# Attention keys transposed on chip, values spread through DRAM, and eight sequences' P-transposed by V in one step

## The chip, the cores and the metric

The kernel runs on one core of one Trainium2 chip. The metric is the device time of one execution in microseconds. The engines are TensorE (PE, with its weight loads as PEld), VectorE (DVE), ScalarE (ACT), GpSimd (POOL) and SyncE (SP); SP, ACT and POOL also issue DMAs, each from its own queue, in program order.

## The reference, cut to what matters

All tensors are float32. There are 32 sequences of 32 tokens of 512 features.

```python
y = x @ W.T + b + 2.0 * (x @ lora_A[slot[b]]) @ lora_B[slot[b]]       # per sequence
q = (y @ Wq) -> 32 heads of 16;  k, v = (y @ Wk), (y @ Wv) -> 8 groups of 16
q, k = rope(q), rope(k)                                               # halves of 8 exchanged, cos and sin tables
P = softmax(causal(q k^T) / 4)                                        # 32 x 32 per head and sequence
x1 = x + (P v, heads joined) @ Wo
z = x1 @ W2.T + 0.5 * (x1 @ A2[label[b]]) @ Bw.T                      # per sequence
out = x1 + sum over the top 2 of 4 experts of gate * 4.0 * (z @ A_e.T) @ B_e.T
```

## The kernel before, in words

The 32 sequences are worked in G = 4 groups of SEQ = 8 sequences (256 tokens, the 256 columns of most products). The product of two float32 matrices is made of three single-pass products of high and low parts (`mm3`: high by high, high by low, low by high), so each of the four big projections (`y_base`, `q_pair` and `q_tile`, `kv_tile`, `project`) consists of 256-column matmuls in threes; ACT makes the high parts (`x_high`, `y_high`, `wq_high`, `ctx_high` and so on) and DVE the low parts (`x_low`, `y_low`, `ctx_low`). Small products (`scores`, `context`, `p_transposes`, `v_spread`, `mid_logits`, `adapter_in`, `y_adapter`) are float32 and appear as two records each in the trace.

Nothing is scheduled by the machine. Each engine has one hand-written list of steps, from which it works in strict order, and steps wait for each other by counting semaphores. The list of PE interleaves the four groups: while the softmax of one group passes through DVE, POOL and ACT, PE works the projections of the next one. The PSUM banks are `FR` (two, for y and q), `SMALL`, `SC` (two, for scores), `YB`, `ZB`, `XB`.

For one group g the steps that the change touches run as follows. `kv_tile(g, 0)` and `kv_tile(g, 1)` put k and v, features on partitions and tokens on columns, into `SMALL`. ACT copies both (`kv_copy`) and makes a copy of k with its halves exchanged in four quarter copies (`k_swap`); POOL multiplies by the tables (`k_times_cos`, `k_times_sin`), adds (`k_sum`) and writes four masked copies of k side by side (`k_blocks(g, r)` into `Kbd`), one for each half r of the eight sequences. `v_spread` on PE, 32 matmuls with a selection matrix, puts v with tokens on partitions into `SMALL` again, and `v_copy` on ACT takes it to `Vbd`. `scores(g, r)` multiplies q by `Kbd` on two halves of the rows of the array. `mask`, `top` and `sums` on DVE, `shift` and `norm` on POOL and `exp` on ACT are the softmax, in four tiles j per group. `p_transposes(g, j)` turns one of them, `pt_copy` takes it to `PT`, and `context(g, r)` multiplies four sequences' `PT` by `Vbd`: 16 matmuls of 64 rows by 32 columns of the array, four column strips in turn, the row half alternating with the strip. `ctx_high` and `ctx_low` split the result and `project` (for group 3 `project_rows` and `project_cols`) multiplies by Wo; `residual` adds x. Then the feed-forward: `mid_logits` with each sequence's folded weights `RS`, `gate_rank`, `gate_weigh`, `gate_rows` on DVE, `mid_transpose`, `mgT_copy`, `mgT_low`, `delta`, and `finish` on DVE, which adds `x1` to the delta, before `store_tile`.

SP's list holds most loads. `next_slots(g)` fetches a group's adapters: 16 DMAs, each with a register load ahead of it. `load_labels(g)` copies eight folded weights into `RS` once `mid_logits(g - 1)` has read the last ones. `load_x(g)` fetches x; for g = 3 it waits until the residual of group 0 has released the buffer. At the start ACT and POOL issue some of the loads too: `load_w`, `load_wq`, and four of the first eight adapters.

Two fillers keep PE at work where it would wait: `keep_clock(n)` issues n matmuls on zeros.

## Time and profile before

| | |
|---|---|
| runs | 159.45, 159.9, 160.68 us; median 159.9 |
| profiled execution | 159.45 us, its span 157.4 us |
| mean granted TensorE clock | 0.995 |
| busy share of the span | PE 93%, PEld 86%, DVE 63%, ACT 49%, POOL 41% |
| instructions | PE 1970, DVE 227, ACT 152, POOL 70 |
| HBM | 10.90 MB read, 2.10 MB written |

The span runs from the first to the last instruction; the 2.05 us between the profiled execution's time and its span lie around it. Matmuls are pipelined, so a matmul record is longer than the step to the next one: where PE is full, it is the distance of the starts that tells what a matmul costs.

### The profile page before, as it was taken

How to read it: one execution, taken by the hardware profiler on the slowest of the kernel's cores; microseconds unless marked ns; L12 is line 12 of the kernel's file. 1: busy time of each engine (PE TensorE's matmuls, PEld its weight loads, DVE VectorE, ACT ScalarE, POOL GpSimd, SP SyncE). 2: the span in 40 equal slices, each digit the busy share in tenths (PEclk: the TensorE clock that was granted, in tenths of full speed). 3: DMA queues.
4: the chain of work that ended last, by engine and by line, in shares of the span. 5: the costliest groups of instructions: out<-in, count | busy, mean ns of one | idle time of the engine just before them, and what ended most of it. 6: DMA issues, size and time to landing. Idle time of an engine off the chain costs nothing.

```text
span 157.4 us, 5010 instructions
## 1 busy us (share of the span) xinstructions
PE 146.5 (93%) x1970; PEld 135.1 (86%) x1970; DVE 99.6 (63%) x227; ACT 76.6 (49%) x152; POOL 65.3 (41%) x70
## 2 busy tenths in 40 slices
PE   6995899999989999999999999999999799699991
PEld 6985799998979997999999898999997699579761
DVE  0583455438849873257599785777839588609692
ACT  4552489911157995214496805170695451620410
POOL 1700000286252449721955594353684566700000
PEclk9999999999999999999999999999999999999997
DMA  5999993212155111431300013310002432133015
GB/s 130 371 295 382 404 394 87 51 33 45 34 157 173 38 42 33 134 116 40 113 24 0 4 67 108 132 47 4 0 0 103 176 110 106 40 134 116 3 67 200
DMA packets 14536, 17.76 MB, mean 113 GB/s; under 512 B 5762, under 2 KB 10370, under 8 KB 14258
## 3 DMA queue, kind: packets, MB, share of 16 engines
q1 hardware_dynamic: 13282, 15.23, 28.9%
q10 hardware_dynamic: 1040, 2.03, 4.2%
q8 instruction: 15, 0.25, 0.7%
q0 software_dynamic: 192, 0.20, 0.4%
q14 instruction: 7, 0.06, 0.1%
HBM read 10.90 MB, written 2.10 MB: 83 GB/s over the span
## 4 chain that ended last, share of the span: by engine, by line
PE 44%; SPq 23%; DMA 8%; DVE 8%; issue 8%; ACT 4%; POOL 3%; DVEq 0%
PE bank L965 30%; PE bank L997 6%; SPq L174 6%; SPq L177 6%; SPq L175 5%; PE bank L1056 4%; DMA xF<-xt 3%; DMA B<-lb 3%; PE bank L978 3%; ACT qx L310 3%; SPq L204 2%; SPq L203 2%; DMA RS<-RL 2%; DVE x L799 2%; POOL ex L527 2%
## 5 line engine op out<-in xcount | busy, mean ns | idle before, releaser
L532 POOL TENSOR_TENSOR sm<-sm,mx 128x512 f32<-128x512 f32 x16 | 17.2, 1074 | 27.1 <-DVE mx L712 27.0
L527 POOL TENSOR_TENSOR ex<-ex,ri 128x512 f32<-128x512 f32 x16 | 17.3, 1089 | 10.1 <-DVE ri L718 10.0
L310 ACT COPY qx<-bank 32x512 f32<-32x512 f32 x32 | 18.5, 578 | 2.7 <-PE bank L1056 1.5
L376 ACT ACTIVATE ex<-sm 128x512 f32<-128x512 f32 x16 | 10.1, 633 | 17.2 <-POOL sm L532 16.9
L997 PE MATMUL bank<-xTh,WTh 128*128 128x256 f32 x64 | 16.5, 290 | 0.0
L310 ACT COPY PT<-bank 128x512 f32<-128x512 f32 (+1 forms) x17 | 9.6, 573 | 13.6 <-PE bank L978 11.9
L997 PE MATMUL bank<-xTl,WTh 128*128 128x256 f32 x64 | 16.1, 282 | 0.0
L997 PE MATMUL bank<-xTh,WTl 128*128 128x256 f32 x64 | 15.9, 279 | 0.0
L707 DVE TENSOR_TENSOR sm<-bank,mixed 128x512 f32<-128x512 f32 x16 | 10.7, 674 | 7.0 <-PE bank L965 5.7
L965 PE MATMUL bank<-cTh,Woh 128*128 128x256 f32 x48 | 13.8, 288 | 0.0
L965 PE MATMUL bank<-cTh,Wol 128*128 128x256 f32 x48 | 13.3, 277 | 0.0
L965 PE MATMUL bank<-cTl,Woh 128*128 128x256 f32 x48 | 13.3, 277 | 0.0
L558 POOL TENSOR_TENSOR qr<-qkc,qks 128x512 f32<-128x512 f32 x8 | 10.5, 1318 | 5.5 <-DVE qkc L725 3.1
L716 DVE TENSOR_REDUCE su<-ex 128x16 f32<-128x512 f32 x16 | 10.8, 677 | 2.2 <-ACT ex L376 2.0
L343 ACT ACTIVATE yTh<-bank,mixed 128x256 fp32r<-128x256 f32 x16 | 6.4, 474 | 11.5 <-PE bank L1030 11.4
L539 POOL TENSOR_TENSOR qkc<-kv,mixed 128x256 f32<-128x256 f32 x4 | 2.9, 731 | 21.8 <-ACT kv L310 21.7
L997 PEld LDWEIGHTS bank<-xTh,WTh 128*128 128x128 f32 x64 | 11.2, 189 | 0.7 <-issue 0.4
L689 DVE TENSOR_TENSOR cTl<-bank,cTh 128x512 fp32r<-128x512 f32 x8 | 5.4, 680 | 9.3 <-ACT cTh L310 9.3
L997 PEld LDWEIGHTS bank<-xTl,WTh 128*128 128x128 f32 x64 | 11.2, 188 | 0.1
L997 PEld LDWEIGHTS bank<-xTh,WTl 128*128 128x128 f32 x64 | 11.2, 188 | 0.0
L712 DVE TENSOR_REDUCE mx<-sm 128x16 f32<-128x512 f32 x16 | 10.8, 675 | 0.1
L978 PE MATMUL bank<-K,ex 128*128 128x128 f32 x64 | 9.4, 280 | 1.5 <-POOL ex L527 1.4
(122 smaller groups left out, 427.9 us busy)
## 6 DMA issues: line engine op xcount, KB each, us to landing
RS<-RL SPq DMA_DIRECT2D x32, 136.0 KB, 2.0
xF<-xt SPq DMA_DIRECT2D x8, 256.0 KB, 3.7
out<-x SPq DMA_DIRECT2D x7, 256.0 KB, 2.1
Wqn<-wq ACTq DMA_DIRECT2D x2, 512.0 KB, 5.0
Wqn<-wo SPq DMA_DIRECT2D x1, 1024.0 KB, 6.1
Wn<-w SPq DMA_DIRECT2D x1, 1024.0 KB, 8.7
x<-small SPq DMA_DIRECT2D x1, 904.0 KB, 6.0
A<-la SPq DMA_DIRECT2D x28, 32.0 KB, 2.0
```

The lines of the kernel that those rows point to most:

```text
L174: slot = eng.value_load(ids[0:1, 0, g * SEQ + s:g * SEQ + s + 1], min_val=0, max_val=SLOTS - 1)
L310: return nc.scalar.copy(dst, src)
L376: nc.scalar.activation(flat(ex[:, j]), flat(sm[:, j % 2]), ACT.Exp, scale=HD ** -0.5).then_inc(exped, 1)
L527: nc.gpsimd.tensor_tensor(ex[:, j], ex[:, j], ri[:, j, :, None].broadcast_to((P, 2 * NG, T)), ALU.mult).then_inc(normed, 1)
L532: nc.gpsimd.tensor_tensor(sm[:, j % 2], sm[:, j % 2], mx[:, j, :, None].broadcast_to((P, 2 * NG, T)), ALU.subtract).then_inc(shifted, 1)
L558: nc.gpsimd.tensor_tensor(qr[:, :, s, :].rearrange("p s h t -> p h s t"), qkc[:, s].rearrange("p h (s t) -> p h s t", t=T), qks[:, s].rear ...
L707: V.tensor_tensor(sm[:, j % 2], SC[j % 2][:].rearrange("p (a s) -> p a s", s=T), small(C_CAUSAL, T)[:, None].broadcast_to((P, 2 * NG, T)), ...
L712: V.tensor_reduce(mx[:, j], sm[:, j % 2], AX.X, ALU.max).then_inc(maxed, 1)
L716: V.tensor_reduce(su[:, j], ex[:, j], AX.X, ALU.add).then_inc(summed, 1)
L965: return nc.tensor.matmul(dst, lhsT, rhs, start=start, stop=stop)
L978: return nc.tensor.transpose(dst, src, ident[0:n, 0:n])
L997: nc.tensor.matmul(FR[c // 2][:, (c % 2) * TOK:(c % 2 + 1) * TOK], WT[u][:, k, P * c:P * (c + 1)], xT[r][:, k], start=first, stop=False, s ...
```

## The change

Keys. `kv_tile(g, n)` exchanges the operands: y is now the stationary one and the two weights, 256 columns, are moving, so that k and v come out with tokens on partitions. `k_cosine` and `k_sine` on DVE multiply straight out of `SMALL` (the exchange of halves is a matter of addresses there), with tables that `key_tables` on POOL lays out once; `k_sum` on POOL adds; `k_transposes` on PE turns the two 128 by 128 blocks, `kT_copy` on ACT takes them to `krT`, and `k_blocks` reads that. `kv_copy`, `k_swap`, `k_times_cos` and `k_times_sin` are gone. The order of the key groups in `Kbd` is exchanged in pairs for the second half r of the sequences.

Values. `v_spread` is gone. `v_copy` writes v from `SMALL` into a zeroed tile `vr`; `save_v` (three DMAs on SP) writes that to a DRAM scratch `vd`, and `spread_v` (four DMAs on SP) reads it back into `Vbd`, both in runs of 64 floats.

P by V. For groups 0 to 2 `contexts(g)` takes the place of `context(g, 0)` and `context(g, 1)`: for each of four places s and four column strips q it issues the matmul of either half r, each on the other half of the rows, into two banks. `PT` has four buffers in place of two. Group 3 keeps its two steps.

The rest. For group 2 the sum of `x1` and delta is made on PE (`carry_cols`, a float32 matmul of 512 columns by the identity, ahead of `delta`) and copied out by ACT (`cols_finish`) in place of DVE's `finish`; `gate_rank` and `gate_rows` of group 3 read the products from PSUM. At the start the first adapter that ACT fetches goes ahead of its casts and both halves of Wq behind them; `keep_clock(4)` inside the first y is moved ahead of it as `keep_clock(6)`, and `keep_clock(6)` near the end is gone. The lists of all engines are reordered.

```diff
-        PT = sb("PT", [P, 2, 4, P])
+        PT = sb("PT", [P, PAIRS, 4, P])
...
+            def save_v(g):
+                sp.wait_ge(vr_sb, 2 * (g + 1))
+                for n, b, k in ((0, 0, 4), (4, 2, 2), (6, 0, 2)):
+                    sp.dma_start(vd[g, b:b + k, 4 * (n // 4):4 * (n // 4) + 4].rearrange("b j t c -> (j t) b c"),
+                                 vr[:, n:n + k]).then_inc(d_vd, 16)
+
+            def spread_v(g):
+                sp.wait_ge(d_vd, 3 * 16 * (g + 1))
+                if g:
+                    sp.wait_ge(ctx_ps, 2 * g)
+                for a in range(4):
+                    sp.dma_start(Vbd[T * a:T * (a + 1)].rearrange("p s h n -> p s (h n)"),
+                                 vd[g, a].rearrange("s t c -> t s c")).then_inc(d_v, 16)
+
...
             load_w(3)
             first_slots()
             load_mix()
+            load_wkv()
             load_constants()
+            load_b()
             load_x(1)
+            load_w2()
             load_small()
-            load_wkv()
             load_wo()
-            load_b()
-            load_w2()
             next_slots(1)
+            save_v(0)
+            spread_v(0)
+            load_x(2)
             next_slots(2)
-            load_x(2)
+            load_labels(0)
+            next_slots(3)
+            save_v(1)
+            load_x(3)
+            save_v(2)
+            spread_v(1)
+            load_labels(1)
+            spread_v(2)
+            load_labels(2)
             load_xres()
-            next_slots(3)
-            load_labels(0)
-            load_x(3)
             store_tile(0, 0)
-            load_labels(1)
             store_tile(1, 0)
+            save_v(3)
+            store_tile(0, 1)
+            spread_v(3)
             store_tile(1, 1)
-            store_tile(0, 1)
-            load_labels(2)
             load_labels(3)
             store_tile(2, 0)
             store_tile(2, 1)
...
-            def kv_copy(g):
-                act.wait_ge(kv_ps, g + 1)
-                copy(flat(kv[:]), SMALL[:]).then_inc(kv_sb, 1)
-
-            def k_swap(g):
-                swap(kx[:], SMALL[:, 0:TOK]).then_inc(kx_sb, 1)
-
             def v_copy(g):
-                act.wait_ge(vs_ps, g + 1)
-                copy(Vbd[:].rearrange("p s h n -> p (s h n)"), SMALL[:]).then_inc(vbd_sb, 1)
+                act.wait_ge(k_cos, g + 1)
+                act.wait_ge(k_sin, g + 1)
+                if g:
+                    act.wait_ge(d_vd, 3 * 16 * g)
+                else:
+                    act.wait_ge(vr_zero, 1)
+                for e in range(2):
+                    copy(vr[:].rearrange("p (b e) (h n) -> p b e h n", e=2, h=2)[:, :, e, :, HD * e:HD * (e + 1)],
+                         SMALL[:, TOK:2 * TOK].rearrange("p (b e h f) -> p b e h f", e=2, h=2, f=HD)[:, :, e]).then_inc(vr_sb, 1)
+
+            def kT_copy(g):
+                act.wait_ge(kT_ps, g + 1)
+                if g:
+                    act.wait_ge(kbd_sb, 2 * g)
+                copy(krT[:], SMALL[:, 0:TOK]).then_inc(kT_sb, 1)
...
+            def cols_finish(half, src):
+                act.wait_ge(dl_ps, TT * (G - 2) + half + 1)
+                copy(x1[:, 0, half], src[:]).then_inc(fin_act, 1)
+
...
+            first_slot()
+            x_high(0, 0)
             w_high(0)
-            x_high(0, 0)
-            load_wq(0)
             w_high(1)
-            first_slot()
             x_high(0, 1)
             w_high(2)
             w_high(3)
+            load_wq(0)
             load_wq(1)
             wq_high(0)
...
+            def key_tables():
+                nc.gpsimd.memset(vr[:], 0.0).then_inc(vr_zero, 1)
...
-                nc.gpsimd.tensor_tensor(kr[:], qkc[:, PH], qks[:, PH], ALU.add).then_inc(k_rope, 1)
+                if g:
+                    pool.wait_ge(kT_ps, g)
+                nc.gpsimd.tensor_tensor(flat(kr[:]), qkc[:, PH], qks[:, PH], ALU.add).then_inc(k_rope, 1)
...
-                pool.wait_ge(k_rope, g + 1)
+                pool.wait_ge(kT_sb, g + 1)
...
+            def k_cosine(g):
+                dve.wait_ge(kv_ps, g + 1)
+                if g:
+                    dve.wait_ge(k_rope, g)
+                else:
+                    dve.wait_ge(tabled, 1)
+                V.tensor_tensor(qkc[:, PH].rearrange("p (n d) -> p n d", n=TT), SMALL[:, 0:TOK].rearrange("p (n d) -> p n d", n=TT),
+                                ktab[:, 0, None].broadcast_to((P, TT, P)), ALU.mult).then_inc(k_cos, 1)
+
+            def k_sine(g):
+                dve.wait_ge(kv_ps, g + 1)
+                if g:
+                    dve.wait_ge(k_rope, g)
+                else:
+                    dve.wait_ge(tabled, 1)
+                for i in range(2):
+                    o = V.tensor_tensor(qks[:, PH].rearrange("p (n a i c) -> p n a i c", n=TT, a=2, i=2)[:, :, :, i],
+                                        SMALL[:, 0:TOK].rearrange("p (n a i c) -> p n a i c", n=TT, a=2, i=2)[:, :, :, 1 - i],
+                                        ktab[:, 1].rearrange("p (a i c) -> p a i c", a=2, i=2)[:, None, :, i].broadcast_to((P, TT, 2, 32)), ALU.mult)
+                o.then_inc(k_sin, 1)
+
...
-            def gate_rows(g, t, n=0):
+            def gate_rows(g, t, n=0, src=None):
+                rows = mid[:, t, 0:E * R] if g < G - 1 else src[:, P * t:P * t + E * R]
...
-            mgT_low(2, slice(0, TT), XB)
             gate_rank(3, slice(0, 1), SC[0])
             gate_weigh(3, slice(0, 1))
             gate_rank(3, slice(1, 2), SC[1], 1)
-            gate_rows(3, 0)
+            gate_rows(3, 0, 0, SC[0])
             gate_weigh(3, slice(1, 2), 1)
-            finish(2, 0, XB)
-            gate_rows(3, 1, 1)
+            gate_rows(3, 1, 1, SC[1])
             mgT_low(3, slice(0, 1), SC[0])
-            finish(2, 1, YB)
             mgT_low(3, slice(1, 2), SC[1])
             finish(3, 0, SC[0])
             last_finish(FR[1])
...
+                dst = SMALL[:].rearrange("p (w n d) -> p n w d", w=2, n=TT)[:, n]
                 for c in range(KT):
-                    i = mm3(SMALL[:, TOK * n:TOK * (n + 1)], [w[:, c, n] for w in Wkv], [z[:, c] for z in yS], c == 0, c == KT - 1)
+                    i = mm3(dst, [z[:, c, P * n:P * (n + 1)] for z in yS], [w[:, c] for w in Wkv], c == 0, c == KT - 1)
                 if n:
                     i.then_inc(kv_ps, 1)
 
-            def v_spread(g):
+            def k_transposes(g):
                 if g == 0:
                     pe.wait_ge(d_K, 16)
-                pe.wait_ge(kx_sb, g + 1)
-                for s in range(SEQ):
-                    for a in range(4):
-                        i = mm(SMALL[T * a:T * (a + 1), 64 * s:64 * (s + 1)], kv[:, 1, T * s:T * (s + 1)],
-                               K[:, C_SEL + 64 * a:C_SEL + 64 * (a + 1)], True, True)
-                i.then_inc(vs_ps, 1)
+                pe.wait_ge(k_rope, g + 1)
+                pe.wait_ge(vr_sb, 2 * (g + 1))
+                for n in range(TT):
+                    i = tr(SMALL[:, P * n:P * (n + 1)], kr[:, n])
+                i.then_inc(kT_ps, 1)
 
...
+                if j == 2:
+                    pe.wait_ge(pt_sb, PAIRS * g + 2)
...
+            def context_part(g, r, s, q, dst):
+                half, e = q // 2, (q + r) % 2
+                rows = slice(2 * T * e, 2 * T * (e + 1))
+                return mm(dst[2 * HD * q:2 * HD * (q + 1), P * s:P * (s + 1)], Vbd[rows, 4 * r + s, half],
+                          PT[rows, 2 * r + half, s], True, True)
+
             def context(g, r, dst):
                 pe.wait_ge(pt_sb, PAIRS * g + 2 * (r + 1))
-                pe.wait_ge(vbd_sb, g + 1)
-                if r:
-                    pe.wait_ge(cT_l, 2 * g + 1)
+                pe.wait_ge(d_v, 4 * 16 * (g + 1))
                 for s in range(4):
                     for q in range(NG // 2):
-                        half, rows = q // 2, slice(2 * T * (q % 2), 2 * T * (q % 2 + 1))
-                        i = mm(dst[2 * HD * q:2 * HD * (q + 1), P * s:P * (s + 1)], Vbd[rows, 4 * r + s, half],
-                               PT[rows, half, s], True, True)
+                        i = context_part(g, r, s, q, dst)
                 i.then_inc(ctx_ps, 1)
+
+            def contexts(g, dst):
+                pe.wait_ge(pt_sb, PAIRS * (g + 1))
+                pe.wait_ge(d_v, 4 * 16 * (g + 1))
+                for s in range(4):
+                    for q in range(NG // 2):
+                        for r in range(2):
+                            i = context_part(g, r, s, q, dst[r])
+                            if s == 3 and q == 3:
+                                i.then_inc(ctx_ps, 1)
 
             def project(g, o, dst):
...
+            def carry_cols(half, dst):
+                pe.wait_ge(x1_sb, TT * (G - 1))
+                pe.wait_ge(mgT_l, TT * (G - 1))
+                nc.tensor.matmul(dst[:], ident, x1[:, 0, half], start=True, stop=False, skip_group_check=True)
...
             keep_clock(10, ZB)
+            keep_clock(6, ZB)
             y_first(0)
             y_first(1)
-            keep_clock(4, ZB)
             y_first_low(0)
...
             q_tile(0, 2)
+            kv_tile(0, 0)
             q_tile(0, 3)
-            kv_tile(0, 0)
             kv_tile(0, 1)
-            y_base(1, 0)
             fold_router(0)
             fold_label_b()
             fold_router(1)
             fold_router(2)
+            k_transposes(0)
             fold_router(3)
             fold_labels(0, ZB)
             fold_labels(1, YB)
...
+            adapter_in(1)
             scores(0, 0)
-            adapter_in(1)
...
+            k_transposes(1)
+            p_transposes(0, 2, YB)
+            y_base(2, 1)
+            scores(1, 0)
+            p_transposes(0, 3, XB)
             adapter_in(2)
-            scores(1, 0)
+            contexts(0, (ZB, YB))
             y_adapter(2, 0)
+            scores(1, 1)
+            y_adapter(2, 1)
             project(0, 0, XB)
...
+            q_tile(3, 3)
+            kv_tile(3, 0)
             p_transposes(2, 0, ZB)
+            p_transposes(2, 1, YB)
             kv_tile(3, 1)
-            q_pair(3)
-            q_tile(3, 2)
-            p_transposes(2, 1, YB)
             mid_transpose(1, 0, XB)
             mid_transpose(1, 1, XB)
-            q_tile(3, 3)
             delta(1, 0, XB)
             delta(1, 1, YB)
-            v_spread(3)
-            context(2, 0, ZB)
+            k_transposes(3)
             p_transposes(2, 2, YB)
             p_transposes(2, 3, XB)
             scores(3, 0)
-            context(2, 1, ZB)
+            contexts(2, (ZB, YB))
             scores(3, 1)
             project(2, 0, XB)
+            project(2, 2, YB)
             project(2, 1, XB)
-            project(2, 2, YB)
             project(2, 3, YB)
             p_transposes(3, 0, FR[0])
             p_transposes(3, 1, FR[1])
...
             context(3, 1, SMALL)
             project_rows(1, SC[0])
             project_cols(0, SC[1])
+            mid_transpose(2, 0, XB)
+            x1_transposes(SC[0])
+            mid_transpose(2, 1, XB)
+            last_transposes(0, FR[0])
             project_cols(1, SMALL)
-            x1_transposes(SC[0])
-            mid_transpose(2, 0, XB)
-            last_transposes(0, FR[0])
-            mid_transpose(2, 1, XB)
+            carry_cols(0, XB)
             mid_logits(3, 0, SC[0])
             last_transposes(1, FR[1])
+            carry(0, SMALL)
+            mid_logits(3, 1, SC[1])
+            carry_cols(1, YB)
             delta(2, 0, XB)
-            mid_logits(3, 1, SC[1])
-            keep_clock(6, ZB)
             delta(2, 1, YB)
             mid_transpose(3, 0, SC[0])
-            carry(1, FR[1])
-            carry(0, SMALL)
             mid_transpose(3, 1, SC[1])
             delta_rows(0, SC[0])
             last_delta(0, SMALL)
+            carry(1, FR[1])
             last_delta(1, FR[1])
```

## Rows read from the trace of the kernel before

**Rows 1.** Windows by stage: length; busy us (count) of PE, PEld, DVE, ACT, POOL; clock; DMA.

```profile
18.70:45.00 26.30, 26.22 (x314) 25.25 (x316) 14.72 (x26) 13.10 (x25) 9.43 (x10) 1.00 0.37 116
45.00:75.00 30.00, 29.55 (x392) 27.58 (x389) 19.12 (x35) 17.38 (x35) 14.27 (x14) 1.00 0.30 93
75.00:105.00 30.00, 30.00 (x460) 27.99 (x459) 22.41 (x50) 16.59 (x33) 18.17 (x19) 1.00 0.19 65
105.00:134.80 29.80, 28.50 (x464) 26.54 (x462) 22.20 (x50) 14.77 (x29) 17.35 (x18) 1.00 0.19 66
134.80:147.00 12.20, 10.23 (x120) 8.33 (x122) 6.23 (x23) 4.09 (x10) 2.55 (x3) 1.00 0.28 94
```

**Rows 2.** Chain that ended last: start, length, what.

```profile
8.83 4.55 DMA B<-lb
...
134.83 0.27 SPq L203
...
143.76 3.06 DMA RS<-RL
146.96 0.72 PE bank L965 x32
...
151.10 0.59 DVE x L799
...
152.43 0.69 DVE x L799
```

**Rows 3.** Timeline of PE, start of the run: start, length, instructions, idle before.

```profile
1.19 4.55 PE L965 MATMUL bank<-still 128*128 128x128 f32 x20 [1.19 <-DVE still L805]
...
13.42 0.73 PE L965 MATMUL bank<-xF,A 128*32 128x64 f32 x32 [1.93 <-DMA B<-lb]
...
16.65 1.61 PE L965 MATMUL bank<-still 128*128 128x128 f32 x12
18.71 0.36 PE L1056 MATMUL bank<-yTh,Wqh 128*128 128x256 f32 x1 [0.46 <-DVE yTl L651]
```

**Rows 4.** DMA issues: engine, count, KB each, median us from issue to landing.

```profile
RS<-RL SPq DMA_DIRECT2D x32, 136.0 KB, 2.0
...
Wqn<-wq ACTq DMA_DIRECT2D x2, 512.0 KB, 5.0
...
A<-la SPq DMA_DIRECT2D x28, 32.0 KB, 2.0
```

**Rows 5.** Timeline of PE around the P by V of group 0.

```profile
58.48 1.08 PE L965 MATMUL bank<-PT,Vbd 64*32 64x128 f32 x32
59.49 1.42 PE L978 MATMUL bank<-K,ex 128*128 128x128 f32 x8
60.83 1.10 PE L965 MATMUL bank<-K,kv 128*32 128x64 f32 x64
61.86 1.08 PE L965 MATMUL bank<-PT,Vbd 64*32 64x128 f32 x32
62.87 0.39 PE L997 MATMUL bank<-xTh,WTh 128*128 128x256 f32 x1
```

**Rows 6.** Groups of instructions: count, busy us, mean ns of one, idle before.

```profile
L564 POOL TENSOR_TENSOR Kbd<-kr,mixed 128x512 f32<-128x512 f32 x8 | 8.7, 1096 | 0.2
...
L310 ACT COPY kx<-bank 32x256 f32<-32x256 f32 x16 | 5.8, 363 | 0.2
...
L689 DVE TENSOR_TENSOR cTl<-bank,cTh 128x512 fp32r<-128x512 f32 x8 | 5.4, 680 | 9.3 <-ACT cTh L310 9.3
...
L310 ACT CAST cTh<-bank 128x512 fp32r<-128x512 f32 x8 | 4.7, 586 | 6.8 <-PE bank L965 6.7
...
L552 POOL TENSOR_TENSOR kr<-qkc,qks 128x256 f32<-128x256 f32 x4 | 2.9, 737 | 0.2
...
L698 DVE TENSOR_TENSOR hT<-bank,mixed 128x256 f32<-128x256 f32 x4 | 1.7, 423 | 5.7 <-PE bank L965 5.7
...
L965 PE MATMUL bank<-x,K 128*128 128x256 f32 x4 | 1.0, 380 | 0.0
```

More of the change, by code:

```diff
@@ L55, in shape_constants, with program @@
     c[:, C_TRI:C_TRI + 2 * E * E] = np.stack([j_before_e, ~j_before_e], 1).reshape(-1)
-    for a in range(4):
-        for half in range(2):
-            for d in range(HD):
-                c[HD * (a + 4 * half) + d, C_SEL + 64 * a + 32 * half + HD * (a % 2) + d] = 1
+    c[:, C_KSIGN:C_KSIGN + HD] = np.where(np.arange(HD) < HD // 2, -1, 1)
     return c
-def program(nc, xt, xn, idt, wt, wq, wkv, wo, w2, mix_in, small_in, lA, lB, consts, out):
+def program(nc, xt, xn, idt, wt, wq, wkv, wo, w2, mix_in, small_in, lA, lB, consts, vd, out):
     ctx = ExitStack()
@@ L1196, in delta @@
                     for u in range(2):
-                        i = mm(dst[:, TOK * k:TOK * (k + 1)], BT[u][:, P * (2 * half + k):P * (2 * half + k + 1)],
-                               flat(mgT[:]), u == 0, u == 1)
+                        i = nc.tensor.matmul(dst[:, TOK * k:TOK * (k + 1)], BT[u][:, P * (2 * half + k):P * (2 * half + k + 1)],
+                                             flat(mgT[:]), start=u == 0 and g < G - 2, stop=u == 1, skip_group_check=True)
                 i.then_inc(dl_ps, 1)
```

371 lines of the change are left out of this document (186 added, 185 removed).

## The prediction

> **What bounds the kernel now.** I read the busy time by stage first. From 18.7 us, when the first query products start, to 134.8 us, when the last full `mid_logits` ends, PE is busy 114.3 of 116.1 us (26.22 + 29.55 + 30.00 + 28.50); DVE stays at 56 to 75% in these stages and POOL at 36 to 61% [rows 1]. So for three quarters of the span PE's list is the bound, and a step taken out of that list is worth its own time, provided that the reordered list finds its operands ready. The 1.8 us in which PE has no record at work are all that better waits alone could give.
>
> After 134.8 us another thing sets the pace. The chain that ended last goes over SP there: `load_labels(3)` starts when `mid_logits(2)` is through, issues eight copies, the last at 143.76, the last of them takes 3.06 us from its issue to landing, and `mid_logits(3, 0)` begins at 146.96: 12.1 us, PE idle for 2 of them [rows 1, 2]. The last 10.4 us are the gates and the delta of group 3 on DVE, with two `finish` steps of group 2 in the chain [rows 2]. Ahead of 18.7 us PE waits 1.93 us for adapters, and a filler follows until y is ready [rows 3].
>
> **The sum** starts from the profiled execution, 159.45 us, of which 2.05 lie around its span of 157.4; it is 0.45 under the median of the three runs.
>
> **1. `v_spread` goes: -4.1.** 64 records start at 60.83 and the next step at 61.86, 1.03 us [rows 5], four times, all inside the stretch where PE is full. The filler `keep_clock(6)` that goes near the end stood where PE waits, and counts nothing.
>
> **2. `k_transposes` comes: +1.1.** Eight transposes of the same size start at 59.49 and the next step at 60.83, part of that being a wait [rows 5]: at most 0.34 us for two. I take 0.27, four times (0.8 to 1.4). `kv_tile` keeps its 24 matmuls of 256 columns with operands exchanged: nothing.
>
> **3. `contexts` for groups 0 to 2: -3.0 (between -3.0 and 0).** One `context` takes 1.01 us (58.48 to 59.49, 61.86 to 62.87) for 32 records [rows 5], that is four strips at work and in each strip only one of the two row halves. The new step puts a matmul on the other half of each strip. What speaks for full overlap is `v_spread`: there four strips stream through all 128 rows, so twice the row traffic is possible, and its 64 records come 16 ns apart [rows 5]. 64 records at that step are 1.03 us, where two `context` steps take 2.02: 1.0 a group. No row of before has eight pieces of the array at work, so the other end is 0.
>
> The Trainium skill, "TensorEngine Tiling (Array Packing)", Restrictions and Gotchas, says that different row tiles can't access one PSUM bank at the same time. Either bank of `contexts` gets both row halves, so by this rule the step would take 2.0 us and the sum would lose this term. The trace of before speaks against it: `context` writes both row halves into one bank, at 31.5 ns a record, as quick per strip as its own passes allow. It becomes a rival all the same.
>
> **4. The other engines: 0.** Keys lose 2 x 0.73 us on POOL and six copies on ACT for each group; DVE gains three products, some 1.0 us a group by the 256-column product of 0.423 [rows 6]. DVE has over 7 us free in each stage of 30 [rows 1], so the cover is there. Without it, 1 us a group would be the price; it is part of term 6.
>
> **5. The start: -1.0 (-2.2 to +0.6).** SP's list up to its last adapter (issued at 8.83, landed 4.55 us later [rows 2]) is as before. What changes is what its bytes compete with: Wq was issued ahead of it and took 5.0 us a half, while an adapter piece lands in 2.0 us as a rule [rows 4]. Wq now follows ACT's first six casts (0.62 us each, from about 4.9 on), so it is issued at 8.6 and 9.0, and the adapters should land near 11.5 in place of 13.4, and PE gets there no sooner anyway: the fillers now stand ahead of y in one piece, and 20 records of them took 4.3 us [rows 3], so that the first y starts about 1.3 us later and its 48 matmuls end near 12.4. Then Wq binds: it lands at 13 to 14 (5.0 us, or less as they have the engines nearly to themselves), four casts on ACT of some 0.6 us ahead of `y_high`, then the 1.9 us from `y_high` to `q_pair` that the trace of before has. That makes 17.0 to 18.0 for the step that was at 18.71 [rows 3]; I take 17.7. The upper bound is the first y being late by its filler with nothing won later. `w2` and `small`, needed near 26, are queued in one row after Wq and have 3 us to spare.
>
> **6. New waits on PE: +2.1 (-1 to +5).** I went through the new list of PE with the durations above and asked at each step whether its operand is there. Three places come out late.
> (a) `y_base(3, 0)` stands some 7 us earlier relative to the load of group 3's x, which can't leave before `residual(0, 1)`; cast, split and the gate steps ahead of the second split on DVE leave PE 0 to 1 us short. 0.5.
> (b) Group 3 has no later group's projections behind its keys. From the end of `kv_tile(3, 1)` the chain is the two products (1.0), `k_sum` 0.74, transposes 0.27, `kT_copy` 0.36, `k_blocks` 1.04 to 1.10 [rows 6], and about 0.1 us at each of five hand-overs, 4.0 us; PE has 0.25 + 0.94 + 0.27 + 0.86 = 2.3 us of other steps there, and the second tile of transposes waits for `finish(1, 1)`, which DVE does behind the two products. 1.9.
> (c) `project(2, 0)` follows `contexts(2)` with only `scores(3, 1)` (1.1) between; both halves have to be cast and split first, 2 x 0.59 + 0.68 and two hand-overs, 2.1 us [rows 6]. 1.0. In groups 0 and 1 the two `y_adapter` steps stand there as well and cover it.
> Together 3.4, less the 1.3 us of waits that PE has in the same places before (119 to 126 us; the stage from 105 shows 1.3 us without a record [rows 1]).
>
> **7. The tail: -0.1 (-0.9 to +0.9).** The 12.1 us of labels are unchanged in kind: the same wait, the same eight copies. PE's own list in between gets `carry_cols(0)` (512 columns; 256 of such a product took two records of 0.25 us step [rows 6], so 1.0), which its 2 us of idle take in. After `mid_logits(3, 0)` two `finish` steps leave DVE, of which the trace shows 0.59 and 0.69 on the chain, 0.9 in effect since one overlapped a copy [rows 2]; in return `cols_finish` stands ahead of the last `mgT_copy` on ACT (0.59), and `carry(1)` (0.5) now comes between the last two deltas, after the last wait. They cancel.
>
> **Values through DRAM: 0.** SP's list carries three more writes and four more reads a group, some 2.8 us of issue, put between steps that it had time for. The path is `v_copy`, issue 1.3 us, landing, issue 1.6 us, landing; a piece of 256-byte runs lands in 2.0 us [rows 4]. `spread_v(1)` is queued behind `save_v(2)`, which waits for `v_copy(2)`: I find it landed about 4 us ahead of `contexts(1)`, and `spread_v(3)` about 4 us ahead of `context(3, 0)`. Groups 0 and 2 have over 10 us.
>
> The Trainium skill, "DMA: Bandwidth & Descriptors", Specifications, gives 512 bytes as the least size for full rate. The adapters' runs of 256 bytes show no such loss at 32 KB, and what 128 KB of them cost no row here shows.
>
> Sum: -4.1 + 1.1 - 3.0 - 1.0 + 2.1 - 0.1 = -5.0 us, so 154.4 us.
>
> **The rivals.**
> A. *Row halves don't overlap* in `contexts` (the rule above, or another limit on eight pieces). Term 3 is 0: 157.4 us.
> B. *Waits eat the gain.* Where PE is no longer full, the softmax of each group (16 tiles, each over DVE, POOL, ACT, DVE, POOL, PE) becomes the bound, or the longer DVE list holds up a split. At the upper end of term 6: 157.3; with the start unimproved too, 158.3.
> C. *Slower: the trip through DRAM.* If a save or a spread took L us to land in place of 2.0, `contexts(1)` would wait L - 6 and `context(3, 0)` 2 (L - 2) - 4, as both trips lie ahead of it. That eats the 5.0 us at L = 6.3, and at L = 8 costs 10 us: 164 us. Against it: 6.3 us is three times the quiet landing, and the DMA engines are 19% busy in the mean from 75 to 135 us [rows 1].
> D. *It doesn't do what it says:* the order moves the steps, but the chain over labels and group 3's softmax ends where it did: 159.4.
>
> **How the numbers follow.** Forecast 0.58, A 0.14, B 0.16, C 0.06, D 0.06. A measurement of this kernel tells about 1% from no change, so "faster" is under 158.3 us. A, the forecast and two thirds of B lie there: 0.83; the rest of B and D: 0.11; C: 0.06. The likeliest time is 154.4. The best case has no new waits (-2.1) and the better start (-1.2): 151.1. Above, the range takes in A and B and ends at 158.0.
>
> **What would show it.** Right: PE stays full from 17 or 18 us, `contexts` is one run of 64 records in about 1.0 us, `mid_logits(2)` ends near 130 and `mid_logits(3, 0)` starts 12 us later. Wrong: `contexts` at 2.0 us (A); PE idle with a DVE or POOL step as releaser in several groups (B); a DMA into `Vbd` as releaser of a `contexts` (C); the distance from `mid_logits(2)` to the end unlike 22.6 us (term 7).

## The result and the profile after

The changed kernel takes 154.09 us in the median of 12 runs (153.02 to 157.91); the kernel before, timed beside it, 159.81 (158.91 to 162.46). The ratio is 0.9626, with a 95% interval from 0.9587 to 0.9666. Ratios here leave out runs more than 1.5% above the fastest of their kernel; the medians keep them. The profiled execution took 154.01 us, its span 152.3, against 159.45 and 157.4.

The windows by stage of the changed kernel, columns as in [rows 1]:

```profile
5.40:11.50 6.10, 5.87 (x51) 5.66 (x49) 3.61 (x6) 2.50 (x5) 2.65 (x5) 1.00 0.90 263
11.50:18.70 7.20, 4.16 (x50) 3.57 (x52) 2.83 (x5) 2.27 (x4) 0.98 (x4) 0.76 0.95 276
18.70:45.00 26.30, 25.84 (x248) 24.86 (x249) 15.92 (x33) 13.37 (x27) 8.83 (x8) 1.00 0.56 185
45.00:75.00 30.00, 29.89 (x368) 28.40 (x367) 20.82 (x42) 15.35 (x31) 15.36 (x14) 1.00 0.24 66
75.00:105.00 30.00, 29.99 (x415) 28.90 (x414) 22.60 (x54) 15.14 (x31) 15.02 (x15) 1.00 0.34 93
105.00:130.00 25.00, 22.25 (x314) 20.66 (x316) 20.11 (x47) 11.61 (x23) 14.45 (x14) 1.00 0.40 130
```

The window from 11.5 us of the kernel before, for comparison:

```profile
11.50:18.70 7.20, 4.77 (x68) 4.08 (x69) 2.75 (x7) 2.71 (x6) 0.00 (x0) 1.00 1.04 380
```

PE is as full as before from 45 to 105 us, has 2.75 us without a record from 105 to 130, and its start has grown worse: in the window from 11.5 us PE works 4.16 of 7.2 us (4.77 before), and the mean granted clock is 0.76 (1.00 before). The DMA engines are no busier there than before. PE's timeline has the steps behind these numbers:

```profile
14.47 1.03 PE L1023 MATMUL bank<-xF,A 128*32 128x64 f32 x32 [3.20 <-DMA B<-lb]
...
19.16 1.60 PE L1023 MATMUL bank<-still 128*128 128x128 f32 x12
21.22 0.36 PE L1114 MATMUL bank<-yTh,Wqh 128*128 128x256 f32 x1 [0.46 <-DVE yTl L679]
...
65.45 1.16 PE L1023 MATMUL bank<-PT,Vbd 64*32 64x128 f32 x64
66.54 0.71 PE L1088 MATMUL bank<-hT,B 64*128 64x128 f32 x8
...
115.60 0.39 PE L1274 MATMUL bank<-mgT,BTh 128*128 128x256 f32 x1 [1.15 <-DVE mgT L846]
...
116.64 0.38 PE L1036 MATMUL bank<-K,kr 128*128 128x128 f32 x2
117.72 1.09 PE L1036 MATMUL bank<-K,ex 128*128 128x128 f32 x8 [0.70 <-DVE x L851]
...
123.13 0.39 PE L1023 MATMUL bank<-cTh,Woh 128*128 128x256 f32 x1 [0.58 <-DVE cTl L717]
...
129.85 1.16 PE L1023 MATMUL bank<-RS,x 128*32 128x68 f32 x64
130.94 1.08 PE L1023 MATMUL bank<-PT,Vbd 64*32 64x128 f32 x32
...
141.69 1.02 PE L1266 MATMUL bank<-x,K 128*128 128x512 f32 x2
142.64 0.68 PE L1023 MATMUL bank<-RS,x1T 128*32 128x68 f32 x32
```

`adapter_in(0)` waits 3.20 us for the last adapter (1.93 in [rows 3]), and the first query product comes at 21.22 us, 2.5 later than in [rows 3]. `contexts(0)` is one run of 64 records, 1.09 us to the next step. From the first query product to the end of `mid_logits(2)` (130.94) there are 109.7 us; before it was 18.71 to 134.83 [rows 2, 3], 116.1. From there to the end of the span it is 21.4 us against 22.6. So the span changed by +2.5 - 6.4 - 1.2 = -5.1 us. The middle one of these three stretches is the steadiest: in the profiles of e1, e9 and e10 below, which work the same steps in it, it takes 109.9, 109.5 and 109.5 us.

### The profile page after: what moved, and what is told of

Same layout as the page of the kernel before. It is cut to its first block, busy times and chain, and to the rows that moved or that the text cites. A ratio compares the mean times of both kernels' runs of the same rounds, so it can differ in the third digit from the quotient of the medians.

```text
span 152.3 us, 4551 instructions
## 1 busy us (share of the span) xinstructions
PE 140.5 (92%) x1718; PEld 129.9 (85%) x1718; DVE 98.5 (65%) x237; ACT 69.8 (46%) x142; POOL 60.9 (40%) x67
## 4 chain that ended last, share of the span: by engine, by line
PE 80%; DVE 5%; SPq 4%; DMA 4%; issue 3%; ACT 1%; POOLq 1%; POOL 1%; DVEq 0%
PE bank L1023 48%; PE bank L1055 12%; PE bank L1114 8%; PE bank L1036 6%; DMA B<-lb 4%; PE bank L1088 3%; PE bank L1274 1%; SPq L174 1%; PE bank L1266 1%; SPq L175 1%; SPq L177 1%; DVE cTl L717 1%; DVE x L851 1%; POOLq L63 1%; POOL ex L560 1%
## 5 line engine op out<-in xcount | busy, mean ns | idle before, releaser
L335 ACT COPY qx<-bank 32x512 f32<-32x512 f32 x32 | 18.5, 578 | 13.0 <-PE bank L1114 11.0
L1023 PE MATMUL bank<-cTh,Wol 128*128 128x256 f32 x48 | 13.4, 280 | 0.0
L1023 PE MATMUL bank<-cTl,Woh 128*128 128x256 f32 x48 | 13.4, 279 | 0.0
L669 DVE TENSOR_TENSOR xTl<-xF,xTh 128x512 fp32r<-128x512 f32 x8 | 5.6, 704 | 9.0 <-ACT xTh L335 9.0
L1023 PEld LDWEIGHTS bank<-cTh,Woh 128*128 128x128 f32 x48 | 9.1, 189 | 1.2 <-DVE cTl L717 1.2
```

Source lines behind the costliest of these rows:

```text
L335: return nc.scalar.copy(dst, src)
L1023: return nc.tensor.matmul(dst, lhsT, rhs, start=start, stop=stop)
```

## The experiments

Each is the changed kernel with one edit unless said otherwise. Ratios are against the kernel before, run on the same chip (its medians 159.4 to 160.7 us).

**e1, the order of ScalarE's start.** Wq is issued among the casts as before.

```diff
-            first_slot()
-            x_high(0, 0)
             w_high(0)
+            x_high(0, 0)
+            load_wq(0)
             w_high(1)
+            first_slot()
             x_high(0, 1)
             w_high(2)
             w_high(3)
-            load_wq(0)
             load_wq(1)
```

> The changed kernel with ACT's first steps in the order of the kernel before (first half of Wq issued behind the first x cast, second half last, ACT's adapter between). In the changed kernel the last adapter landed 5.6 us after its issue, PE waited 3.2 us for it, and the first query product came at 21.2 us. Theory 1: Wq, issued late and in one piece, leaves the DMA engines short of work at first and then shares them with the last adapters. Then this run has its first query product at 18.5 to 19.5 us and takes 1.5 to 2.5 us off, 151.5 to 152.6 us. Rival: the adapters' own many small pieces set the landing, whatever is issued beside them; then the first query product stays at 21 us and the time at 153.6 to 154.6 us. Third: Wq ahead of the adapters delays them further; then it is 155 us or more.

Measured: 153.80 us (151.66 to 158.0), ratio 0.9615 (0.9563 to 0.9666), no difference from the changed kernel. In its profile, of its quickest run (151.66 us), the wait for the last adapter is 0.77 us and the first query product at 18.49; but so it is in e2 (0.58 and 18.43) and e6 (0.88 and 18.49), whose start is the changed kernel's. The start varies from run to run, and Wq's place doesn't decide it.

**e2, two contexts in place of one.**

```diff
-            contexts(0, (ZB, YB))
+            context(0, 0, ZB)
+            context(0, 1, YB)
```

The same for groups 1 and 2.

> The changed kernel with contexts(g) of groups 0 to 2 replaced by context(g, 0) and context(g, 1), one behind the other, all else equal. Theory: the row halves overlap only because the two are interleaved, so each group's step goes from 1.09 to about 2.0 us and the time rises by 2 to 2.9 us, to 156.1 to 157.0 us (a part may be hidden in group 2, where PE waits for the context split anyway, but there the wait begins later too). Rival: the new layout alone (the other row half for the second four sequences) does it, since PE may overlap the end of one with the start of the next; then the step is 1.1 to 1.5 us and the time within 0.7 us of 154.1.

**e5, the same row half for both.** In `contexts` the row half is `q % 2` for either r, so that the matmuls of r = 1 read rows that aren't theirs: their part of the result is another.

```diff
-                        half, e = q // 2, (q + r) % 2
+                        half, e = q // 2, q % 2
```

> The changed kernel, contexts(g) still interleaved, but the matmuls of both halves r of the sequences use the same half of the rows (q % 2 in place of (q + r) % 2, which means that the second half r reads the wrong values; nothing else differs). In the run with two steps one behind the other they took 1.49 us together, which is seven times 0.213 us, as if the first four of the second step ran beside the last four of the first. Theory: what makes 1.09 us out of two steps is that the two halves of the rows of one strip work at the same time; then the step here is eight matmuls per strip, 8 x 0.213 = 1.7 to 2.0 us, and the time rises by 0.5 to 2 us. Rival: the order alone (two banks in turn) does it; then the step stays at 1.1 us and the time at 154.

Measured: e2 154.31 us (153.05 to 154.67), ratio 0.9641 (0.9587 to 0.9695); e5 155.12 (154.12 to 156.2), ratio 0.9744 (0.9682 to 0.9805). PE's timeline, e2 first, then e5:

```profile
62.77 1.56 PE L1023 MATMUL bank<-PT,Vbd 64*32 64x128 f32 x64
64.26 0.71 PE L1088 MATMUL bank<-hT,B 64*128 64x128 f32 x8
```

```profile
64.05 2.02 PE L1023 MATMUL bank<-PT,Vbd 64*32 64x128 f32 x64
66.00 0.71 PE L1088 MATMUL bank<-hT,B 64*128 64x128 f32 x8
```

With one half in each strip the step is 1.95 us, with both 1.09. So the halves work at the same time, into the same banks. In e5's profile the stretch from the first query product (19.85) to the end of `mid_logits(2)` (132.08) takes 112.2 us in place of 109.7: the 0.86 us come out three times, and the median hides a part only because this profile's start is 1.4 us better. That it is the matmuls that overlap, and not only their weight loads, can be estimated from the rows: in one strip a matmul of 64 columns took 0.13 us (`v_spread`: 1.03 us, eight in a strip) and one of 128 columns 0.25 (`context`: 1.01 us, four in a strip), so the time goes with the columns; in `contexts` one of 128 columns comes every 0.14 us. The rule of the Trainium skill ("TensorEngine Tiling (Array Packing)", Restrictions and Gotchas), on which rival A stood, does not describe this step. In e2 the next step starts 1.49 us after the first of the 64 records, which is what e2's rival expected, and not its theory of 2.0. A reading that fits, but isn't shown apart: the two `context` steps overlap only where the last matmuls of one meet the first of the other. One behind the other, they get half of what the interleaved order gets (0.5 of 0.9 us). e2's time (ratio 0.9641 against 0.9626) can't show the other half: its profiled run has the good start.

**e3, the spread's matmuls again.** 32 matmuls of the shape of `v_spread`, into a bank that the next step overwrites, ahead of each `k_transposes`.

```diff
+                for s in range(SEQ):
+                    for a in range(4):
+                        mm(SMALL[T * a:T * (a + 1), 64 * s:64 * (s + 1)], kr[:, s // 4, T * (s % 4):T * (s % 4 + 1)], K[:, 0:64], True, True)
```

> The changed kernel with 32 matmuls of v_spread's shape (128 rows by 32 columns, 64 moving columns) put ahead of the two transposes of each k_transposes; their result is overwritten and read by nobody. Theory: PE's list is still the bound, so four times 1.03 us come on top, 157.5 to 158.2 us, and a little more in group 3, where keys wait for PE. Rival: PE has waits now that take them in; then the time rises by under 2 us, below 156.1 us.

Measured: 158.26 us (156.83 to 158.4), ratio 0.9885 (0.9828 to 0.9942): 4.2 us more than the changed kernel, as its theory said. PE's timeline shows the step at 1.03 us:

```profile
62.15 1.10 PE L1023 MATMUL bank<-K,kr 128*32 128x64 f32 x64
63.18 0.44 PE L1036 MATMUL bank<-K,kr 128*128 128x128 f32 x2
```

Four times 1.03 are 4.1: time put into PE's list comes out whole at the end. From the first query product (21.03) to the end of `mid_logits(2)` (135.16) it is 114.1 us in place of 109.7.

**e4, group 2's last sum on VectorE again** (`finish` in place of `carry_cols` and `cols_finish`).

```diff
-            cols_finish(0, XB)
-            cols_finish(1, YB)
+            finish(2, 0, XB)
+            finish(2, 1, YB)
...
-            carry_cols(0, XB)
-            carry_cols(1, YB)
```

> The changed kernel with group 2's last sum back on DVE (finish in place of carry_cols on PE and cols_finish on ACT). Theory of the prediction: what leaves DVE and what comes on PE and ACT cancel, so the time stays within 0.5 us of 154.1. Rival: the two sums on DVE lie on the chain of the last gates and cost their 0.7 to 1.2 us; then 154.8 to 155.3 us. Third: carry_cols(0), which PE does right ahead of mid_logits(3, 0), now sets that step; then its start comes 0.3 to 0.9 us earlier, and with the two sums on DVE the total is about equal, but by two opposite amounts that the trace shows.

Measured: 154.77 us (153.09 to 156.49), ratio 0.9648 (0.9594 to 0.9702). `mid_logits(3, 0)` starts 11.2 us after `mid_logits(2)`, 0.5 sooner than in the changed kernel, where the step begins at 142.64 as `carry_cols(0)` ends; here it waits for the labels again:

```profile
144.45 0.68 PE L1020 MATMUL bank<-RS,x1T 128*32 128x68 f32 x32 [0.26 <-DMA RS<-RL]
```

From there to the end it takes 10.35 in place of 9.66. The two nearly cancel, which is the third of its expectations.

**e6, group 1's values later.** `spread_v(1)` behind `load_labels(1)`.

```diff
-            spread_v(1)
             load_labels(1)
+            spread_v(1)
```

> The changed kernel with spread_v(1) put behind load_labels(1) on SP's list, so that group 1's values are fetched some 9.5 us later; all else equal. In the changed kernel spread_v(1) was issued from 87.3 to 89.2 us and landed near 91.3, contexts(1) started at 94.7: 3.4 us to spare. Theory (the prediction's third rival as a mechanism): the values land at about 100.8 us, contexts(1) waits 6.1 us for a DMA into Vbd, and the time rises by 4 to 6 us (a part is won back where PE waited in group 3), to 158 to 160 us. Rival: PE's later work isn't tied so closely, or the slack is larger than the trace shows; then under 2 us.

Measured: 161.88 us (160.73 to 162.92), ratio 1.0147 (1.0079 to 1.0215). PE's timeline:

```profile
102.08 1.96 PE L1023 MATMUL bank<-PT,Vbd 64*32 64x128 f32 x64 [4.61 <-DMA Vbd<-vd]
```

Rival C's mechanism exists: 4.61 us of wait where 6.1 was expected. The time is above the 158 to 160 expected, but not all of the 7.8 us over the changed kernel is the values': the profile also has 3.71 us of wait for group 3's x (see e8), which goes out on SP ahead of the moved step, and after either wait PE runs slower (granted clock 0.66 from 85 to 90 and from 102 to 107 us). In the profile of the kernel as changed the last `Vbd` transfer of group 1 has landed 3.4 us ahead of `contexts(1)`, and nothing waits for one.

**e7 and e8, the start.** e7 puts `y_first_low(3)` and eight fillers ahead of `adapter_in(0)`, so that PE stays at work while the adapters come; e8 moves one adapter pair of group 0 from SP's list to ScalarE's.

```diff
             y_first_low(2)
+            y_first_low(3)
+            keep_clock(8, ZB)
             adapter_in(0)
-            y_first_low(3)
```

```diff
-POOL_SLOTS, ACT_SLOTS = 3, 1
+POOL_SLOTS, ACT_SLOTS = 3, 2
```

> The changed kernel with y_first_low(3) ahead of adapter_in(0) and keep_clock(8) between them, so that PE works through most of the wait for the first adapters. In the changed kernel's profile PE waited 3.2 us there, the granted clock of the stretch from 11.5 to 18.7 us was 0.76 and the matmuls behind the wait took up to twice as long; other profiles of the same start waited 0.6 to 3.0 us. Theory: the wait, and the clock that falls in it, make the spread of the changed kernel's runs (151.7 to 158 us in all kernels with this start); then the median falls by 1 to 2 us, to about 152.5 to 153 us, the spread shrinks, and the granted clock stays at 1.0 to the query products. Rival: the spread comes from when the adapters land; then the filler wins only the 0.9 us of y_first_low(3) and loses some of it where they land early: 153.5 to 154.5 us with the same spread.

> The changed kernel with two of the first eight adapters fetched by ACT and three by SP in place of one and four (the constant ACT_SLOTS). SP's last adapter is then issued near 7.3 us in place of 8.8. Theory: the landing follows the issue, so the adapters are there 1 to 1.5 us sooner, the first query product comes at 18 to 19.5 us and the time falls by 1 to 2 us, to 152 to 153 us. Rival: the DMA engines' backlog sets the landing, not the issue; then the last adapter takes longer from issue to landing (over 6 us) and the time stays at 153.6 to 154.6 us. Against both: ACT's casts start about 1.2 us later, so the first y may come later by that.

Measured: e7 157.22 us (155.24 to 162.22), ratio 0.98 (0.9732 to 0.9868); e8 157.26 (155.17 to 158.69), ratio 0.9833 (0.9774 to 0.9892). Both miss: the first query product came earlier (19.47 and 18.25), and both kernels are slower than the changed one. Their timelines show where at least a part of it went, for SP and PE of e7:

```profile
76.86 2.33 SPq L188 DMA_DIRECT2D xF<-xt  x2
```

```profile
84.87 0.39 PE L1055 MATMUL bank<-xTh,WTh 128*128 128x256 f32 x1 [2.61 <-DVE xTl L669]
```

and for e8 (its profiled run, 158.69 us, is the longest of its six), with PE's windows around the wait (length; busy us and count; granted clock; DMA share; GB/s):

```profile
79.69 0.94 SPq L188 DMA_DIRECT2D xF<-xt  x2
```

```profile
86.60 0.58 PE L1055 MATMUL bank<-xTh,WTh 128*128 128x256 f32 x1 [5.44 <-DVE xTl L669]
```

```profile
81.00:87.00 6.00, 0.56 (x4) 0.74 0.25 83
86.60:91.20 4.60, 4.60 (x24) 0.56 0.31 70
```

This is `y_base(3, 0)`, which needs group 3's x. Its transfer stands on SP behind the eight adapter pairs of `next_slots(3)` and `save_v(1)`, here in the changed kernel:

```profile
74.02 0.38 SPq L177 DMA_DIRECT2D B<-lb  x1
74.44 1.48 SPq L210 DMA_DIRECT2D vd<-vr  x3
75.97 0.94 SPq L188 DMA_DIRECT2D xF<-xt  x2
```

SP works that list at its own pace, about 1.55 us a pair and more where an issue is held up. In the nine profiles up to e8 x was issued between 74.35 and 79.69 us, and not in step with PE: at 74.35 and 74.91 with the first query product at 18.49 and 18.43 (e1, e2), at 78.06 and 79.69 with 18.49 and 18.25 (e6, e8), at 75.97 with 21.22 (the changed kernel). Where `y_base(3, 0)` waited, it started 6.9 to 8.8 us after the issue. `residual(0, 1)`, which frees the buffer, had ended at 72.2 to 77.4 us: 0.7 us ahead of x in the changed kernel, but 2.7, 3.6, 5.8 and 7.5 us in e4, e7, e6 and e8, which wait 2.46, 2.61, 3.71 and 5.44 us for it. The changed kernel itself escapes narrowly in its profile: PE gets there at 84.09, late from its bad start. After its wait PE runs on in e8 at a granted clock of 0.56 for 4.6 us, which adds to the bill.

**e9 to e11, x ahead.** The transfer moves to behind the sixth pair; e10 adds e8's edit, e11 adds two moves of PE's list instead (with a bank and the waits that go with them).

```diff
             def next_slots(g):
...
-                load_slots(sp, g, range(SEQ), d_slot[g % 2])
+                first = SEQ if g < 3 else 6
+                load_slots(sp, g, range(first), d_slot[g % 2])
+                if g == 3:
+                    load_x(3)
+                    load_slots(sp, g, range(first, SEQ), d_slot[g % 2])
...
             save_v(1)
-            load_x(3)
```

> The transfer of group 3's x moves on SP's list from behind all eight adapter pairs and save_v(1) to behind the sixth pair. Theory (SP's list is a second bound up to 76 us, and y_base(3,0) pays for it): in the profiles so far x was issued at 74.4 to 79.7 us wherever TensorE stood, y_base(3,0) could start 6.9 to 8.7 us after that, and TensorE was there 6.8 us after mid_logits(0,0), so that it waited 2.5, 3.7, 2.6 and 5.4 us in four of them and hardly in five. residual(0,1), which frees the buffer, ended at 72.2 to 75.3 in the same profiles: with the issue right behind it the wait is gone. The median falls from 154.1 to 152.0 to 153.5 and the highest run stays under 155.5. Rival (the runs are long because of a lower granted clock, and the wait only goes with it): median 154 and runs up to 158 as with the kernel as changed.

> The same move, together with the second adapter pair on ScalarE's list, which alone took 157.3. SP theory: the earlier start (first query product 18.3) is no longer eaten, the wait of 5.4 us ahead of y_base(3,0) is gone, and the median is 152 to 153, some 4 to 5 us less than without the move. Rival (the second pair on ScalarE's list costs by itself, through the clock or ScalarE's own work): it stays above 155.5.

> The move of x, and besides p_transposes(2,2) ahead of delta(1) into another bank with k_transposes(3) between the two deltas, and carry_cols(0) behind mid_logits(3,1). Theory (each wait of TensorE's list is worth itself): against the kernel with only x moved, the waits of 1.15 and 0.70 us ahead of delta(1) and p_transposes(2,2) go, and 0.5 us of the 0.5 to 1.0 that mid_logits(3,0) stood behind carry_cols: 1.5 to 2.5 us less, 150 to 152. Rival (the releasers are late by themselves, so that the next step waits in their place): within 0.7 us of the kernel with only x moved.

| | pair on SP | pair on ScalarE |
|---|---|---|
| x behind eight pairs | 154.09 (153.02 to 157.91) | 157.26 (155.17 to 158.69) |
| x behind six pairs | 153.85 (150.88 to 156.16) | 150.98 (150.45 to 151.20) |

The ratios are 0.9498 (0.9402 to 0.9594) for e9 and 0.9446 (0.9396 to 0.9495) for e10. SP's and PE's timelines of e10:

```profile
63.02 1.58 SPq L177 DMA_DIRECT2D B<-lb  x1
...
72.44 0.81 SPq L188 DMA_DIRECT2D xF<-xt  x2
```

```profile
13.12 0.73 PE L1026 MATMUL bank<-xF,A 128*32 128x64 f32 x32 [0.55 <-issue]
...
18.42 0.36 PE L1117 MATMUL bank<-yTh,Wqh 128*128 128x256 f32 x1 [0.46 <-DVE yTl L682]
```

x goes out at 72.44, right behind `residual(0, 1)` (72.42), and the wait is gone; all six runs lie within 0.75 us, with a mean granted clock of 0.998 or 1.000. That fits two bounds: neither edit alone brings the median below 153.8, both together bring it to 151.0, below the 152 to 153 expected. The intervals of the two ratios overlap, so what is clear is the spread: e9's quickest run, 150.88 us, is as short as e10's, and e1's 151.66 us, with x behind eight pairs, came with x out at 74.35 and no wait. Both edits together leave no long run among six. e9 missed its size (152.0 to 153.5 was expected, no run above 155.5); in its profile the start is the bad one again. The first row of PE's waits in e9's profile:

```profile
PE bank L1026 <- DMA B<-lb: 3.6, 1, 3.6
```

e11 took 153.28 us (151.35 to 154.36), ratio 0.9537 (0.946 to 0.9614). Its start was bad as well (2.8 us of the same wait), so it is compared with e9 step by step:

```diff
+            p_transposes(2, 2, ZB)
             delta(1, 0, XB)
-            delta(1, 1, YB)
             k_transposes(3)
-            p_transposes(2, 2, YB)
+            delta(1, 1, YB)
...
-            carry_cols(0, XB)
             mid_logits(3, 0, SC[0])
             last_transposes(1, FR[1])
             carry(0, SMALL)
             mid_logits(3, 1, SC[1])
+            carry_cols(0, XB)
```

```profile
115.13 0.39 PE L1281 MATMUL bank<-mgT,BTh 128*128 128x256 f32 x1 [0.71 <-DVE mgT L849]
...
118.38 1.16 PE L1026 MATMUL bank<-Kbd,qr 64*128 64x128 f32 x16 [1.06 <-POOL Kbd L602]
```

From the end of `kv_tile(3, 1)` to `scores(3, 0)` e11 takes 4.78 us and e9 4.77: the waits of 1.15 and 0.70 us are replaced by 0.71 and 1.06. The rival was right here; the chain over group 3's keys (VectorE, GpSimd, PE, ScalarE, GpSimd) ends when it ends. The later `carry_cols(0)` gains nothing either: `mid_logits(3, 0)` comes 0.6 us sooner after `mid_logits(2)` than in e9, and the end takes 0.8 longer after it.

**e12, the pair in the kernel before.** Only `ACT_SLOTS` is 2 in place of 1.

> The kernel before with only the second adapter pair on ScalarE's list, the edit that together with the earlier transfer of x took the changed kernel from 153.9 to 151.0. Theory (that edit mends a loss of the changed kernel: there the last adapter landed 14.4 us into the run, here 13.4, and in the mended kernel adapter_in begins at 13.1): at most 0.3 us of start are to be had here, and group 3's x has 5 us to spare here, so the time stays within 1% of 159.5. Rival (the edit is worth 2 to 3 us in any kernel, and the changed kernel's lead is partly borrowed from it): 156.5 to 157.5.

Measured: 160.58 us (159.15 to 162.72) against 160.39 (158.77 to 162.12), ratio 1.0037 (0.999 to 1.0085). First query product at 18.55, 0.16 earlier. The pair on ScalarE mends a loss of the changed kernel and gives nothing by itself.

## Why the prediction was right, and where it was not

The time was 154.1 where 154.4 was predicted, and the three terms that make up the gain hold. The agreement of the sum is partly luck: in the profile terms 5, 6 and 7 were off by +3.5, -1.0 and -1.1 us, and steps that no term priced gave 1.5 us; these cancel.

- **Term 1 (-4.1): right.** The step is gone, PE's stages are as full as before, and e3 puts 4.2 us back with it.
- **Term 2 (+1.1): right,** slightly high: 0.22, 0.21, 0.14 and at most 0.38 us, 0.9 together.
- **Term 3 (-3.0): right.** 1.09 us in place of 2.02, three times: -2.8. e5 shows the cause (1.95 us without the second row half), e2 that the interleaved order is needed for the whole of it. Rival A falls.
- **Term 4 and the values through DRAM (0): right in the kernel as run.** (For the six copies of a group that leave ScalarE three come; its count goes from 152 to 142.) The DMA view of the profile after has, with KB each and the median us to landing:

```profile
Vbd<-vd SPq DMA_DIRECT2D x16, 64.0 KB, 2.1
...
vd<-vr SPq DMA_DIRECT2D x4, 128.0 KB, 2.0
vd<-vr SPq DMA_DIRECT2D x8, 64.0 KB, 1.8
```

So 128 KB in 256-byte runs land as quickly as an adapter; the loss under 512 bytes that the Trainium skill states ("DMA: Bandwidth & Descriptors", Specifications) doesn't show in the landing at this size. It shows in what the runs cost the DMA engines. The row of the main queue on the profile's page, before and after (packets, MB, share of 16 engines over the span):

```profile
q1 hardware_dynamic: 13282, 15.23, 28.9%
q1 hardware_dynamic: 21922, 17.23, 36.4%
```

That is 45.5 and 55.4 us of all 16 engines, so an estimated 5.0 us for each MB more, against 3.0 for each MB before. No wait of PE for `Vbd` shows in this profile. The 3.4 us of slack are what stands between the kernel's profile and e6's wait.
- **Term 5 (-1.0): wrong in sign in the profile, +2.5.** The step that failed is "the adapters should land near 11.5 in place of 13.4". The last one was issued at 8.82 as before and landed at 14.43, while the DMA engines were 95% busy (104% before). It was not Wq's place (e1). Of the 2.5 us only 1.05 are the later landing. The rest is the clock: from `adapter_in(0)` to the first query product it takes 6.75 us (14.47 to 21.22) in place of 5.29 (13.42 to 18.71 [rows 3]), as the window has a mean granted clock of 0.76. In e5, whose adapters landed as late, PE waited less, the window's clock is 1.00, and the same steps take 5.28:

```profile
14.57 0.73 PE L1023 MATMUL bank<-xF,A 128*32 128x64 f32 x32 [1.94 <-DMA B<-lb]
...
19.85 0.35 PE L1114 MATMUL bank<-yTh,Wqh 128*128 128x256 f32 x1 [0.45 <-DVE yTl L679]
```

In the good starts (e1, e2, e6, e10) PE gets the last adapter at 13.1 to 13.2 and the first query product comes at 18.4 to 18.5 (18.25 in e8), a gain of 0.2 to 0.5: at best half of the term. Nor does Wq bind there, as the term had it: in e2 its last cast ends at 15.33, and `y_high` starts at 16.51, when PE is through with y.
- **Term 6 (+2.1): mis-sized, +1.1 in the profile.** The waits that PE's timeline names between the first query product and the end of `mid_logits(2)` are 2.74 us after (1.15, 0.70, 0.31 and 0.58) and 1.61 before, where 3.4 and 1.3 were forecast. Places (b), with 1.15 + 0.70 us for the 1.9 forecast, and (c), 0.58 and an issue gap of 0.31 for 1.0, were found where they were put; (a) cost nothing in this profile. Terms 1 to 3 (-4.1 + 0.9 - 2.8 = -6.0) and the +1.1 leave -1.5 of the -6.4, which no term had. Added up from start to start by kind of step, it lies in steps that are the same work in both kernels: `kv_tile` -0.5 (priced at nothing in term 2), `p_transposes` -0.5, `y_base` -0.3, `scores` -0.2. Why they are shorter, by the exchanged operands, by the order or by short waits that the timeline doesn't name, no run tells apart.
- **Term 6(a) (0.5): the right step, the wrong bound.** The prediction let the load of x be held by `residual(0, 1)` and took SP's new issues to stand "between steps that it had time for". [rows 1 to 6] don't show SP's list as a bound for x, and it became one: x stood behind 12.4 us of adapter issues and `save_v(1)`. The wait is 0 in the profile of after and 2.5 to 5.4 us in e4, e6, e7 and e8. Terms 5 and 6(a) also pulled against each other: with queries from 17.7, as forecast, PE would have reached `y_base(3, 0)` 62.9 us later (84.09 - 21.22), at 80.6, and x issued at 75.97 is ready 6.9 us later at the earliest, at 82.9. Whether the better start is given back there depends on when SP gets to x: e6 and e8 gave it back, e1, with x out at 74.35, kept it.
- **Term 7 (-0.1): -1.2.** `mid_logits(3, 0)` came 11.7 us after `mid_logits(2)` in place of 12.1, now behind `carry_cols(0)`; the end after it took 9.66 in place of 10.44. e4 finds 0.7 us of the second part in `finish` leaving DVE, which the prediction had set against `cols_finish` and `carry(1)`.

Why some profiles have the bad start (3.2 us of wait, 3.0, 3.6 and 2.8 in e3, e9 and e11, with the same code for which e2 shows 0.6) and why SP holds single issues for 1.0 to 1.6 us in place of 0.38, in other places each time, stays open. That the spread of the changed kernel's runs comes from these two bounds is shown by e10 only in so far as it ends with both edits.

## What to carry to other kernels

When a reordered list is priced, price the issuing queues as engines too: here SP, which the table of busy time doesn't list, was a second bound, and with it the same edit of the start cost 3 us by the medians (e8) or gained 3 (e10 against e9). A gain in one of two bounds can measure as nothing or as a loss until the other is moved as well, so a failed repair should be tried again together with the next one. Two steps that use different parts of the array are best interleaved matmul by matmul; one behind the other in the list, they got half of the overlap here.

## What the hardware did that I had not expected

A wait of PE can cost more than its length. With 3.2 us of waiting the window from 11.5 to 18.7 us has a mean granted clock of 0.76, and the steps behind the wait take 1.46 us more than before; with the 1.94 us of e5 the window stays at 1.00 and they take no longer. After 5.44 us in e8 the next 4.6 us run at 0.56, near the lower of the two levels (1.2 of 2.4 GHz); the 12 matmuls of `y_base(3, 0)` take 2.73 us there, against 1.37 in e10. Eight pieces of 64 x 32, both row halves of four strips, gave 64 records in 1.09 us; the same number on four pieces 1.95.
